# Second attention: the value matmuls of a head pair issued behind the score matmuls of the even step instead of behind the projection piece of the odd step

### What does this kernel compute?

```python
# x: (16, 112, 256), context: (16, 375, 192); 16 heads of 64
def _L1_xattn_ref(query, context, w_q, w_kv, w_out, b_out):
    q = query @ w_q
    kv = context @ w_kv
    k, v = jnp.split(kv, 2, axis=-1)
    ...
    scores = jnp.einsum('bhqd,bhkd->bhqk', q, k) * SCALE
    attn = jax.nn.softmax(scores, axis=-1)
    out = jnp.einsum('bhqk,bhkd->bhqd', attn, v)
    out = out.transpose(0, 2, 1, 3).reshape(B, NQ, INNER)
    return out @ w_out + b_out

x = x + _L1_xattn_ref(_layernorm(x, axis=-1), ctx_768, w_q, w_kv, w_out, b_out)
```

### What was edited?

The value matmuls of heads h-2 and h-1 are issued in the even step h, between the score matmuls and the piece, and no longer in the odd step h+1 behind its piece. Those of the last pair of a batch go to step 0 of the next batch. ScalarE's and VectorE's programs stay as they are.

```diff
@@ -1762,15 +1762,15 @@
                         transposes(b, u, h)
                         if h % 2 == 0 and (more or h + 4 < H1):
                             scores(*following(b, u, h + 4))
+
+                        if h % 2 == 0 and h > 0:
+                            values(b, u, (h - 2) // 2)
+                        elif h == 0 and not (isinstance(b, int) and b == 0):
+                            values(b - 1, 1 - u, HPAIRS - 1)
                         if h == Y_AT and not (isinstance(b, int) and b == 0):
                             project(b - 1, 1 - u)
                         if more:
                             piece(b + 1, 1 - u, h)
-
-                        if h % 2 and h > 1:
-                            values(b, u, (h - 3) // 2)
-                        elif h == 1 and not (isinstance(b, int) and b == 0):
-                            values(b - 1, 1 - u, HPAIRS - 1)
                     if not more:
                         values(b, u, HPAIRS - 1)
                         project(b, u)
```

### Where does the old version spend its time?

How to read it: one execution, slowest core, us unless ns; L and a number is a source line. 1 busy time by engine, 2 the same in 40 slices (tenths; PEclk the granted TensorE clock), 3 DMA queues, 4 the chain that set the end, 5 groups by cost and what they waited for, 6 DMA issues and landing times. The chain is left out here.

```text
span 1694.7 us, 36497 instructions
## 1 busy us (share of the span) xinstructions
PE 1308.4 (77%) x12272; PEld 966.0 (57%) x12273; DVE 988.7 (58%) x2058; ACT 823.3 (49%) x2036; POOL 326.3 (19%) x322
## 2 busy tenths in 40 slices
PE   4788778346886888888039999999999999754544
PEld 3555445235775777777025777777777777522434
DVE  5733634655652222222467777777777777589874
ACT  3464355315754444444035556555555565555441
POOL 1243234407000000000620000000000000035674
PEclk9999879756997999999659999999999999965777
DMA  5011211037532011100250000000000000000001
GB/s 158 20 34 31 73 39 37 13 133 225 162 99 73 31 34 33 32 31 28 83 149 1 10 20 10 9 9 9 9 18 9 9 0 1 29 26 1 1 1 44
DMA packets 42839, 73.45 MB, mean 43 GB/s; under 512 B 4426, under 2 KB 31188, under 8 KB 42148
## 3 DMA queue, kind: packets, MB, share of 16 engines
q1 hardware_dynamic: 39684, 65.02, 12.5%
q0 software_dynamic: 3072, 7.34, 1.3%
HBM read 50.76 MB, written 14.68 MB: 39 GB/s over the span
## 5 line engine op out<-in xcount | busy, mean ns | idle before, releaser
L1805 ACT ACTIVATE a_pT<-psum 125x336 f32<-125x336 f32 x256 | 115.1, 450 | 145.2 <-PE psum L1720 145.0
L1854 DVE TENSOR_REDUCE a_max<-psum 112x2 f32<-112x750 f32 x128 | 119.9, 937 | 65.2 <-PE psum L1709 65.2
L1492 DVE TENSOR_TENSOR m_h_lo<-m_xn,m_h_hi 128x512 f16<-128x512 f32 x70 | 48.5, 693 | 185.0 <-ACT m_h_hi L1430 185.0
L1423 ACT ACTIVATE m_xn<-psum,m_b 128x128 f32<-128x128 f32 x280 | 79.9, 368 | 151.4 <-PE psum L1358 148.5
L1797 ACT ACTIVATE a_p<-psum,a_max 112x375 f32<-112x375 f32 x256 | 146.4, 572 | 8.0 <-DVE a_max L1854 6.9
L1720 PE MATMUL psum<-ident,a_p 112*125 112x112 f32 x768 | 137.0, 287 | 6.1 <-DVE a_p L1864 4.6
L1720 PEld LDWEIGHTS psum<-ident,a_p 112*125 112x125 f32 x768 | 110.0, 187 | 36.1 <-DVE a_p L1864 7.6
L1636 POOL TENSOR_TENSOR a_base<-xs,a_bo 112x256 f32<-112x256 f32 x16 | 13.7, 858 | 529.6 <-DVE xs L1881 529.6
L1864 DVE TENSOR_SCALAR a_p<-a_p,a_recips 112x375 f32<-112x375 f32 x256 | 112.4, 441 | 5.0
L1295 POOL DMA_INDIRECT m_xn<-m_outs,m_pos x32 | 29.9, 934 | 392.2 <-DMA m_outs<-m_out 382.8
L1358 PE MATMUL psum<-m_xbT_hi,m_w_hi 128*128 128x128 f16 x560 | 92.4, 228 | 15.0 <-issue 7.5
(11 more groups left out here) (300 smaller groups left out, 3870.9 us busy)
## 6 DMA issues: line engine op xcount, KB each, us to landing
m_raw<-m_w_in SPq DMA_DIRECT2D x36, 512.0 KB, 4.1
a0h_vb<-a_v SPq DMA_DIRECT2D x16, 421.9 KB
a0kv_ctx<-ctx_in SPq DMA_DIRECT2D x16, 375.0 KB, 8.0
a_ctx<-ctx_in SPq DMA_DIRECT2D x16, 375.0 KB, 3.0
m_rows<-zeros SPq DMA_DIRECT2D x1, 4480.0 KB, 18.0
m_xn<-m_rows SPq DMA_DIRECT2D x35, 128.0 KB, 2.1
m_outs<-m_out SPq DMA_DIRECT2D x35, 128.0 KB, 1.7
f_raw<-L_ffn_w_in SPq DMA_DIRECT2D x2, 1024.0 KB, 6.5
```

Source lines behind the costliest of these rows:

```text
L1423: last = nc.scalar.activation(br[half][:, f * P:(f + 1) * P], psum[:, 2 * u + half, f * P:(f + 1) * P], ACT.Relu, bias=m.b1[:, e, half * H ...
L1805: nc.scalar.activation(pT[h % T_BUFS][:, :], ps_pt, ACT.Copy).then_inc(s["p_out"], 1)
L1854: v.tensor_reduce(neg_max[h // 2 % 4][:, :], psum[0:NQ, first:first + 2, 0:NK], AX.X, ALU.max, negate=True).then_inc(s["max"], 1)
```

### How long did it take before?

| what | value |
|---|---|
| time, median of 3 | 1698.12 us (1696.4 to 1698.2) |
| profiled execution: time / span | 1696.47 us / 1694.7 us |
| granted TensorE clock, whole span | 0.89 |
| busy share of the span: PE, PEld, DVE, ACT | 77%, 57%, 58%, 49% |
| 1100 to 1200 us, in the second attention: PE, PEld, DVE, ACT busy | 100.00, 70.09, 72.49, 58.24 us |
| granted clock there | 1.00 |

### What did the forecast say?

The prediction took TensorE to bound the stage. Its terms, -15.6 us saved in pairs, +13 us bank waits and +2 us in the last batch, summed to no change to speak of: 1697.5 us, range 1688 to 1707.

### Did it help?

About level: a run takes 0.22% more time than it did.

| | before | with the change |
|---|---|---|
| time, median | 1696.73 us | 1699.67 us |
| ratio to before, 95% interval | | 1.0022 (1.0012 to 1.0032) |
| profiled execution: time / span | 1696.47 / 1694.7 us | 1703.03 / 1701.3 us |

The change makes the kernel 0.22% slower, about 3.7 us (2.0 to 5.4). Only TensorE's order has changed.

What follows compares the result with a forecast made beforehand.

Steps and rivals of the forecast that it cites:

- distances between starts on TensorE are what counts: TensorE in this stage: it never rests there, so the distance between starts of its groups counts; no size given.
- one change between kinds of matmul is saved per pair: TensorE, even step: values between scores and piece put both half-array kinds together, saving an estimated 0.19 us per pair.
- The forecast's rival: TensorE, scores to values: this switch costs as much as the one removed, gain halves, waits stand: 1706 us; slower 0.30.
- four pairs gain 0.19 us each and two, with a short k piece in the odd step, 0.14: Six pairs of a batch on TensorE: 1.04 us gained per batch, over 15 batches 15.6 us.
- the opening pairs lose 0.42 us each: Pairs opening a half of the heads wait for o_hi and o_lo to free the output bank: 31 times, 13 us lost.
- The forecast's bound: ScalarE's output bank read, o_hi, can start at most 0.47 us sooner, so o_lo ends 2.77 us after the transposes.
- the last batch loses 2 us: Last batch, without pieces: its even transposes wait openly for the copy, 2 us lost, a guess.

### Why the forecast of no change was wrong by a little

**The main cause.** The kernel is 0.22% slower, 3.7 us (2.0 to 5.4), because the saving on TensorE is given back. In each batch six pairs of heads gain 0.71 us and the two pairs that open a half of the output bank lose 0.77. They come to the bank before VectorE has read it out: in front of their values TensorE sits idle for 0.39 and 0.48 us. In the whole trace 26 such waits add up to 10.8 us. In the mean of ten full batches gain and loss are 0.69 and 0.72 us, so a full batch takes 36.26 us instead of 36.23, and what is left over is 1.9 us lost in the last batch and 0.7 us in the first. With ScalarE's and VectorE's reads of the bank moved one step earlier, nothing else changed, the wait was gone, a batch took 35.32 us, and the kernel was 0.35% faster than before the change (interval 0.18 to 0.53).

In the words used here, a batch has 16 steps, one for a head. Each has the head's transposes and a piece of the projection of q, k or v for the next batch. An even step also has scores of a pair of heads, and the values of a pair were moved into it from the odd step. A v pair or a k pair is the stretch from the even transposes to the next even ones, with pieces of that kind in it; a v piece takes some 1.1 us, a k piece some 0.8.

**That distances between starts on TensorE are what counts: right.** The gain of a v pair and the loss at the bank were both read off such distances, and the sum of the pairs is the batch. The busy share of TensorE in the page would not have told it, since it went down from 77% to 76% while the kernel got slower.

**That one change between kinds of matmul is saved per pair: right.** Scores use half of the array's rows, values half of its columns, everything else the whole array. A pair with v pieces went from 4.47 to 4.28 us. The forecast's rival, that the switch from scores to values would cost as much as the one removed, is out: from the start of the scores to the next group it takes 0.62 us in front of the values (1155.20 to 1155.82) as it did in front of a piece (1180.47 to 1181.09). With the values in the same even step but behind its piece, it took 4.47 us again, so standing next to the scores is what saves. This fits the Trainium skill, "TensorEngine Tiling (Array Packing)", section "Key Properties", which says that a change of tiling mode drains TensorE. By that rule the old order has four such changes in a pair and the new one three, and the trace agrees: 0.19 us less.

**That four pairs gain 0.19 us each and two, with a short k piece in the odd step, 0.14: wrong in size, and this term carries the error.** The forecast summed 1.04 us gained per batch; the trace shows 0.71, over 15 batches a shortfall of 5 us. The two pairs between v pieces gained 0.20 and 0.19, as forecast. But four of the six have a k piece in their odd step, not two. The forecast gave these four 0.66 us together, two of them at the full 0.19, and they gained 0.13, 0.07, 0.06 and 0.06, 0.32 in all.

There is only one bank for transposes, and behind a k piece the even transposes must wait for ScalarE's copy of the odd ones. In a k pair they start 1.16 us after the odd ones after the change, and in a run in which ScalarE made that copy ahead of an eviction 1.11 us, where the piece ends; the pair then took 3.74 us instead of 3.80. So the copy sets that part. Their first weight load starts 0.03 us ahead of them (1178.16 and 1178.19), where behind a v piece it starts 0.21 us ahead (1154.58 and 1154.79), and they take 0.48 us to the scores instead of 0.41; no run changed this load alone. The estimate took off about 0.05 for the wait and nothing for the load. In the pair with the output projection it is VectorE and not the copy: its normalising of the next head took 0.68 us there, where it takes 0.41 in other steps, and ended at 1174.31, behind the copy at 1174.21, and with the copy made earlier this pair stayed as long as it was. That run as a whole took 0.6% longer than the kernel before the change, since the read of the output bank came later and the two waits grew to 0.76 and 0.92 us.

**That the opening pairs lose 0.42 us each: nearly right, and a little too much.** They lose 0.38 and 0.34 us in the mean of ten batches (0.43 and 0.34 in the one shown). Over 31 such pairs that is about 2 us less than the 13 forecast, which by luck hid part of the shortfall above. The forecast's bound, that ScalarE's read could start at most 0.47 us sooner, was too tight: it starts 1.46 us after the odd transposes instead of 2.05, and VectorE's ends after 2.67 us instead of the 2.77 forecast. Its own figures also give 0.34 us with a handover 0.1 us earlier and not 0.37, since 3.50 less 3.06 is 0.44. The source was named rightly: with those two pairs alone left in the odd step, no wait for the bank remained and the kernel was 0.24% faster than before the change.

**That the last batch loses 2 us: right in size, though a guess.** It has no pieces. In the old order scores or values stood between any two groups of transposes and hid what the next ones wait for; in the new one only the even step has something to hide it. The forecast named ScalarE's copy alone; the trace puts the longer waits down to VectorE's normalised scores in some steps and to the copy in others, in one such wait the two ended 0.1 us apart. A pair takes 3.03 us instead of 2.75, and from step 4 to step 12 it takes 15.92 instead of 14.01. With the old order in the last batch alone that stretch was back at 14.01 us, and the kernel at 1.0004 of the time before (0.9993 to 1.0015).

**The first batch was left out.** The stretch from its first transposes into step 5 of the second batch is 0.7 us longer at full clock. The same waits for the output bank make it so: with the reads of the bank moved one step earlier it took 45.83 us, 0.40 less than before the change.

### What carries over to other kernels?

Matmuls that use part of the array are best issued next to each other, since one change of kind fewer was worth 0.2 us here, which the busy time does not show. Work that is issued earlier also asks earlier for its output buffer. When a producer is moved by a step, move the reads that free its buffer by a step as well, or the wait takes the gain.

### What did the runs show of the hardware?

The transposes cost 0.32 us to the next start between two full-array pieces, 0.41 between a long piece and the scores, 0.48 there when their first weight load started only 0.03 us ahead, and 0.51 between values and scores. So both sides of a small group must be looked at for its price.

The granted clock can fall for some microseconds in the thin parts of a stage that otherwise keeps it at 1.00. In the kernel with the early bank reads it was 0.51 from 1435 to 1440 us, in the last batch, after a stretch of 5 us in which TensorE was busy for 3.69 us; the last stretch of that kernel was 2.5 us longer than in the kernel with the whole change and the late reads. The kernel before went through its last batch at 1.00 with TensorE busy for 3.4 to 4.7 us of each 5. The first stretch of the kernel with the whole change had such a fall too, worth about 1.1 us. Such a fall in one profile is nearly as large as the effect studied here, so the parts were compared at full clock where there was a run at full clock.
